# A four-layer attention kernel: hops between engines recounted in its static order, zeroing and folding moved, and products on zeros added

**Profile.** How to read it: one execution, slowest core, us unless ns; L and a number is a source line. 1 busy time by engine, 2 the same in 40 slices (tenths; PEclk the granted TensorE clock), 3 DMA queues, 4 the chain that set the end, 5 groups by cost and what they waited for, 6 DMA issues and landing times.

```text
span 487.4 us, 6613 instructions
## 1 busy us (share of the span) xinstructions
PE 411.0 (84%) x2298; PEld 241.8 (50%) x2298; DVE 267.9 (55%) x668; ACT 257.3 (53%) x444; POOL 37.0 (8%) x27
## 2 busy tenths in 40 slices
PE   4887578989789889997799978988798998998885
PEld 1556445666445446544355535644354554554452
DVE  5304534455587686611597439765455466556651
ACT  2214326545356666765366745559467446456641
POOL 9921102200000000000000000000000000000000
PEclk9989869988899999999899989999999999999998
DMA  9501430060160150005100010000000000000000
GB/s 347 222 0 42 111 107 1 4 165 6 47 86 2 46 78 11 1 1 86 46 1 0 1 46 1 1 1 0 1 1 1 2 0 1 0 2 11 1 1 11
DMA packets 8928, 18.23 MB, mean 37 GB/s; under 512 B 1568, under 2 KB 6688, under 8 KB 8256
## 3 DMA queue, kind: packets, MB, share of 16 engines
q1 hardware_dynamic: 8896, 17.81, 14.0%
HBM read 11.12 MB, written 2.36 MB: 28 GB/s over the span
## 4 chain that ended last, share of the span: by engine, by line
PE 65%; DVE 11%; ACT 11%; issue 6%; DMA 3%; SPq 3%; DVEq 0%; ACTq 0%
PE ps_o L804 7%; PE ps_r L686 7%; PE ps_o L876 6%; PE ps_r L689 6%; PE ps_t L723 6%; PE ps_t L859 4%; DVE row_max L913 3%; ACT probs L1078 3%; PE ps_t L772 3%; PE ps_t L777 2%; PE ps_g L837 2%; ACT q_tiles L1092 2%; PE ps_g L845 2%; PE ps_g L848 2%; PE ps_g L841 2%
## 5 line engine op out<-in xcount | busy, mean ns | idle before, releaser
L913 DVE TENSOR_REDUCE row_max<-ps_r 128x1 f32<-128x512 f32 x132 | 87.8, 686 | 35.8 <-PE ps_r L689 30.0
L689 PE MATMUL ps_r<-k_tiles,q_tiles 128*128 128x512 f32 (+1 forms) x192 | 84.3, 468 | 18.7 <-DVE row_max L917 7.5
L1078 ACT ACTIVATE probs<-ps_t 128x1024 f32<-128x1024 f32 x66 | 67.1, 1022 | 46.3 <-PE ps_t L723 37.8
L689 PEld LDWEIGHTS ps_r<-k_tiles,q_tiles 128*128 128x128 f32 x192 | 37.8, 201 | 52.0 <-DVE row_max L913 19.8
L1178 ACT ACTIVATE probs<-biased,neg_max 128x512 f32<-128x512 f32 x64 | 46.3, 723 | 31.3 <-DVE neg_max L927 31.2
L927 DVE CUSTOM_DVE_ANT_0 biased<-ps_r,neg_mask 128x512 f32<-128x512 f32 x64 | 43.3, 688 | 30.6 <-PE ps_r L686 30.2
L723 PE MATMUL ps_t<-q_tiles,k_tiles 128*128 128x512 f32 x160 | 57.3, 440 | 2.9 <-ACT q_tiles L1092 2.7
L917 DVE CUSTOM_DVE_ANT_0 biased<-ps_r,dist_b 128x256 bf16<-128x256 f32 x64 | 25.5, 422 | 24.6 <-PE ps_r L689 23.6
L1092 ACT ACTIVATE q_tiles<-ps_t 2x512 fp32r<-2x512 f32 x48 | 28.2, 588 | 18.4 <-PE ps_t L700 17.8
L723 PEld LDWEIGHTS ps_t<-q_tiles,k_tiles 128*128 128x128 f32 x160 | 30.0, 195 | 14.8 <-ACT q_tiles L1092 4.5
L859 PE MATMUL ps_t<-w_sb,probs 128*128 128x128 f32 x256 | 34.5, 278 | 2.2 <-ACT probs L1178 2.2
(11 more groups left out here) (147 smaller groups left out, 596.5 us busy)
## 6 DMA issues: line engine op xcount, KB each, us to landing
w_sb<-rest_w SPq DMA_DIRECT2D x1, 4224.0 KB, 15.7
k_tiles<-k_dram_x SPq DMA_DIRECT2D x16, 128.0 KB, 5.2
q_tiles<-hidden SPq DMA_DIRECT2D x32, 64.0 KB
k_tiles<-k_dram SPq DMA_DIRECT2D x16, 128.0 KB, 5.0
q_tiles<-hidden SPq DMA_DIRECT2D x8, 128.0 KB
k_tiles<-ctx_n SPq DMA_DIRECT2D x4, 256.0 KB, 4.5
w_sb<-early_w SPq DMA_DIRECT2D x1, 832.0 KB, 5.7
ctx_sb<-ctx_t SPq DMA_DIRECT2D x1, 512.0 KB, 4.1
```

The source lines that it names most:

```text
L689: pe.matmul(to[:, 0:s.keys], q_tiles[:, s.b, r.hp, g.g, r.j, q], k_tiles[:, s.b, r.hp, g.g, 0:s.keys], start=True, stop=True).then_inc(row ...
L913: dve.tensor_reduce(to, src[:, 0:SK], AX.X, ALU.max, negate=True).then_inc(row_free, 1)
L1078: ins = act.activation(to.rearrange("p c j q -> p (c j q)"), flat, ACT.Exp)
```

**Timings so far.**

| what | before |
|---|---|
| median of 3 runs | 490.3 us (490.25 to 494.22) |
| the profiled execution | 489.17 us, its span 487.4 us |
| TensorE busy | 411.0 us, 84% of the span |
| VectorE busy | 267.9 us, 55% |
| ScalarE busy | 257.3 us, 53% |
| granted TensorE clock, mean | 0.962 |
| chain that ended last | TensorE 65%, VectorE 11%, ScalarE 11%, issue 6%, DMA 3% |

**Task.**

```python
x = L0(x, ctx)      # one head: softmax((x Wq)(ctx Wk)^T) (ctx Wv) + x
x = L1(x, ctx)      # 16 heads of 8: self-attention with a distance bias, norm; cross-attention
                    # to ctx, norm; silu(a) * b feed-forward of 512, norm
x = L2(x, x_ctx)    # norms, 16 heads of 8 to norm(ctx); + out Wo; x + silu(x W1) W2
x = L3(x, ctx)      # 16 heads of 64, masked softmax, Wfc, residual, norm
```

**Change tried.** The edit has six parts. (1) `at` puts a step at the same tick as its predecessor where TensorE hands over to another engine, where anything hands over to SyncE, or where both are on the same engine and the predecessor is not in `LONG`; otherwise one tick later. `SHIFT_LAG` grows by one for the layers s, x and 2, and the normalisation of the last layer moves to the tick behind its value product. (2) The products that fold the biases of the values (`fold`) leave the chain of layer s, batch 0, and stand behind the values of layer 0, batch 0. (3) The shift rows of `q_tiles` are zeroed once per layer and batch by two DMAs issued with the keys (`k_in`), not by two DMAs in each of two query moves. (4) In layer 0 VectorE adds up the four chunks of the exponentials, and TensorE multiplies the mean matrix with that sum once, where it did it with each chunk. (5) The value product of layer 0, batch 1, stands behind the projections of the keys of batch 0. (6) `keep_warm` issues 12 products of bf16 zeros (128x512) ahead of the first load, and 12 more ahead of the first row of layer s.

```diff
--- before.py
+++ after.py
@@ -118,8 +118,20 @@
 MOVED = [0, 0]
 
 
+LONG = ("silu_exp", "silu_log", "silu_recip", "q_lo", "q_split", "q_scale", "ffn_bias", "ffn_gate", "sums", "sum_log",
+        "sum_recip", "silu_product")
+
+
+def hop(before, then):
+
+
+    if before.eng == then.eng:
+        return 1 if before.name in LONG else 0
+    return 0 if before.eng == "PE" or then.eng == "SP" else 1
+
+
 def at(step, tick):
-    step.tick = max([tick] + [s.tick + (0 if s.eng == step.eng == "PE" else 1) for s in step.after])
+    step.tick = max([tick] + [s.tick + hop(s, step) for s in step.after])
     STEPS.append(step)
     step.moved = list(MOVED)
     return step
@@ -196,21 +208,22 @@
         end = chain(b, tick, first, [Step("DVE", "residual0")])
         queries = stacks(Turned("q_s", b), end, tick)
         keys = stacks(Turned("k_s", b), end, queries.tick)
+        LAST_KEYS.append(keys.tick)
         value = at(Step("PE", "v_s", after=end, b=b), keys.tick)
         scales = []
         for r in range(2):
             scales.append(at(Step("DVE", "q_scale_s", r, after=scales[-1:], full=queries, b=b), queries.tick + 1))
         queries.scales = scales
         VSREADY[b] = at(Step("ACT", "v_s_copy", after=[value], b=b), keys.tick + 3)
+        if b == 0:
+            FOLDED.append(chain(b, VSREADY[b].tick, [VSREADY[b]], [Step("PE", "fold"), Step("DVE", "fold_add")])[0])
         splits = [at(Step("DVE", "q_split_s", r, full=queries, b=b), queries.tick + 3) for r in range(2)]
         QREADY["s", b, 0] = at(Step("SP", "q_move_s", after=splits, b=b), splits[1].tick + 1)
         MOVED[b] += 1
         SPLIT_K[b] = at(Step("DVE", "k_split", turned=keys, b=b), keys.tick + 3)
         KSREADY[b] = at(Step("SP", "k_move", after=[SPLIT_K[b]], b=b), SPLIT_K[b].tick + 1)
-        end = [VSREADY[b]]
+        end = [VSREADY[b]] + FOLDED
     elif layer == "s":
-        if b == 0:
-            first = chain(b, tick, first, [Step("PE", "fold"), Step("DVE", "fold_add")])
         end = chain(b, tick, first, [Step("PE", "out_proj", "os"), Step("DVE", "residual", "bos")])
         end = norm(b, tick, end, "g1", "e1", "x")
         end = q_stacks(b, tick, end, "qx", "x", "x", "x")
@@ -252,9 +265,9 @@
     return end
 
 
-VSREADY, KSREADY, SPLIT_K, FC0 = {}, {}, {}, {}
+VSREADY, KSREADY, SPLIT_K, FC0, LAST_KEYS, FOLDED = {}, {}, {}, {}, [], []
 MOVE_TICKS, K_OUT_TICKS = 4, 2
-SHIFT_LAG = {"0": 2, "s": 3, "x": 2, "2": 2}
+SHIFT_LAG = {"0": 2, "s": 4, "x": 3, "2": 3}
 PV_LAG = {"s": 4, "x": 3, "2": 3}
 
 
@@ -298,6 +311,7 @@
         back = [VALUES3[i - 2][2]] if i >= 2 else []
         turn = at(Step("ACT", "recip_turned", i, after=[val] + back, b=s.b), 0)
         norm3 = at(Step("DVE", "normalise3", i, after=[turn], b=s.b), 0)
+        norm3.tick = turn.tick = val.tick + 1
         VALUES3[i] = (rec, val, norm3)
         last = [norm3]
         if p == PAIRS - 2:
@@ -353,6 +367,8 @@
             _vs.append(Values(_group, 1, _ti[2:4]))
         for _v in _vs:
             _t = _v.items[-1].tick + (2 if _s.layer == "0" or _g == SG - 1 and _v is _vs[-1] else PV_LAG[_s.layer])
+            if (_s.layer, _s.b) == ("0", 1):
+                _t = LAST_KEYS[0] + 1
             while _t in PV_AT:
                 _t += 1
             _v.tick = _t
@@ -413,7 +429,7 @@
 _x1, _20 = last_pv("x", 1) + 1, tick_of_row("2", 0)
 _31 = tick_of_row("3", 0)
 spread([PREP_ITEMS["keys3", c] for c in range(4)], max(tick_of_row("x", 1) + 32, PREP_ITEMS["v2"].tick + 6), _x1 - 2)
-spread([PREP_ITEMS["vals3", c] for c in range(4)], _x1, _20)
+spread([PREP_ITEMS["vals3", c] for c in range(4)], _x1, max(_20, _x1 + 40))
 spread([PREP_ITEMS["vals3", c] for c in range(4, 8)], max(_31, last_pv("2", 1)) + 2, tick_of_row("3", 1) - 6)
 spread([PREP_ITEMS["keys3", c] for c in range(4, 8)], _20, _31 - 20)
 KX = [at(Step("Pool", "k_high", turned=PREP_ITEMS["kx"]), PREP_ITEMS["kx"].tick + 1)]
@@ -510,6 +526,7 @@
         queries3 = (q3_0, q3_1)
         vals = {"s": v_s, "x": v_x, "2": v_2}
         c_sq = c_rstd = kf
+        nothing = biased[:, :, :].rearrange("p t q -> p (t q)")
         k_stack = ctx_n[:, :].rearrange("p (g n) -> p g n", g=SG)
         shift0 = k_high[0:2, 0:NQ].bitcast(F32)
         k_dram = {k: nc.dram_tensor(f"k_dram_{k}", [B, 4 * 2, HD * SG, SK], F32, kind="Internal").ap() for k in "x2"}
@@ -560,15 +577,18 @@
         q_zeroed, k_zeroed = sem("query_tiles_zeroed"), sem("key_tiles_set")
         q_moved = [[sem(f"queries_moved_{b}_{r}") for r in range(2)] for b in range(B)]
         k_out = {k: sem("keys_out_" + k) for k in "x2"}
+        q_cleared = [sem(f"shift_rows_cleared_{b}") for b in range(B)]
         k_back = [sem(f"keys_back_{b}") for b in range(B)]
+        zeros_made = sem("zeros_made")
         k_moved = [sem(f"keys_moved_{b}") for b in range(B)]
         q_lo_s = sem("low_parts_of_queries")
+        chunks_added = sem("chunks_added")
         done = {"PE": sem("steps_by_tensor"), "ACT": sem("steps_by_scalar"), "DVE": sem("steps_by_vector"),
                 "Pool": sem("steps_by_gpsimd"), "SP": sem("steps_by_sync")}
         stored = sem("stored")
         N_FIRST, N_EARLY, N_REST = 4, 2, 1
 
-        MOVED_BY = {("s", 0): 64, ("x", 0): 160, ("2", 0): 256, ("s", 1): 0, ("x", 1): 96, ("2", 1): 192}
+        MOVED_BY = {("s", 0): 64, ("x", 0): 128, ("2", 0): 192, ("s", 1): 0, ("x", 1): 64, ("2", 1): 128}
 
         def w(name):
             t, (o, n) = next((t, off[name]) for t, off in ((w1_sb, OFF1), (w2_sb, OFF2), (w3_sb, OFF3)) if name in off)
@@ -621,6 +641,10 @@
                     layer = s.args[0]
                     sp.wait_ge(k_out[layer], 16 * 2 * B)
                     sp.wait_ge(turn_full, SLOT["s" if layer == "x" else "x", b].groups[-1].t_items[-1].m + 1)
+                    for hp in range(2):
+                        nothing = k_tiles[66:68, 0, 0, :, :].bitcast(F32).rearrange("p g n -> p (g n)")
+                        sp.dma_start(q_tiles[shift_rows(hp), b, hp, :, :, :].bitcast(F32).rearrange("p g j q -> p (g j q)"),
+                                     nothing).then_inc(q_cleared[b], 16)
                     for i in range(4):
                         for again in range(2):
                             rows = slice(32 * i + 16 * again, 32 * i + 16 * (again + 1))
@@ -645,10 +669,6 @@
                         rows, gs = slice(32 * i, 32 * (i + 1)), slice(2 * r, 2 * (r + 1))
                         sp.dma_start(q_tiles[rows, b, i // 2, gs, i % 2, :].bitcast(F32),
                                      queries[rows, gs, :]).then_inc(q_moved[b][r], 16)
-                    for hp in range(2):
-                        nothing = k_tiles[66:68, 0, 0, 0:2, :].bitcast(F32).rearrange("p g n -> p (g n)")
-                        sp.dma_start(q_tiles[shift_rows(hp), b, hp, gs, :, :].bitcast(F32).rearrange("p g j q -> p (g j q)"),
-                                     nothing).then_inc(q_moved[b][r], 16)
                 elif name == "store":
                     sp.dma_start(out[:, of(b)], y[:, of(b)]).then_inc(stored, 16)
                 sp.sem_inc(done["SP"], 1)
@@ -656,7 +676,13 @@
 
         @block.tensor
         def _(pe):
+            def keep_warm(n, to):
+
+                for i in range(n):
+                    pe.matmul(to, nothing[:, 0:P], nothing[:, :], start=True, stop=True)
+
             def row(r):
+
                 g, s = r.group, r.group.slot
                 to = ps_r[:, r.n % R_BANKS, :]
                 if r.n >= R_BANKS:
@@ -665,9 +691,12 @@
                 first = r.hp == r.qt == r.j == 0
                 if first and s.layer in "sx2":
                     if s.layer == "s":
+                        if s.b == g.g == 0:
+                            keep_warm(12, to)
                         pe.wait_ge(k_moved[s.b], 32)
                     elif g.g == 0:
                         pe.wait_ge(k_back[s.b], 128 if s.layer == "x" else 256)
+                        pe.wait_ge(q_cleared[s.b], 32 if s.layer == "x" else 64)
                     half = 0 if s.layer == "s" else g.g // 2
                     pe.wait_ge(q_moved[s.b][half], MOVED_BY[s.layer, half])
                 if s.layer == "0" and first:
@@ -792,8 +821,8 @@
                     p = probs[:, v.items[0].e % RING, :, :, :]
                     for c in range(4):
                         pe.matmul(o[:, 0:SQ], vals0[:, s.b * 4 + c, :], p[:, c // 2, c % 2, :], start=(c == 0), stop=(c == 3))
-                    for c in range(4):
-                        mm = pe.matmul(o[:, SQ:2 * SQ], w("mean"), p[:, c // 2, c % 2, :], start=(c == 0), stop=(c == 3))
+                    pe.wait_ge(chunks_added, s.b + 1)
+                    mm = pe.matmul(o[:, SQ:2 * SQ], w("mean"), sums[:, SQ:2 * SQ], start=True, stop=True)
                 else:
                     high, low = g.g // 2, g.g % 2
                     for c in range(2):
@@ -880,6 +909,8 @@
                     mm = pe.transpose(o[:, SQ + qt * P:SQ + (qt + 1) * P], recip_wide[:, i % 2, qt, :], w("ident"))
```

(13 more changed lines are left out.)

**Predicted.** TensorE was taken to bound the kernel, busy 411.0 of 487.4 us. Gains of 15.5 us less 2.5 for stalls made 13 us, so 477 us was predicted, range 465 to 489 us.

**Effect.** New time over old: 0.9595, so faster.

| what | before | changed |
|---|---|---|
| median | 492.26 us (4 runs, 490.25 to 495.16) | 472.23 us (4 runs, 471.7 to 474.01) |
| ratio | | 0.9595, 95% interval 0.9528 to 0.9662 |
| span of the profiled execution | 487.4 us | 469.7 us |
| granted TensorE clock, mean | 0.962 | 0.982 |

The account below looks back on a forecast made before the run.

Parts of the forecast that it names:

- TensorE's idle time, 76 us: What a new order can win over the whole kernel, less about 6 us before the first load and 10 at the end.
- The fold, 3 us: Bias-folding products, 3.7 us of the chain, go where TensorE is busy 15.8 of 25 us; about 3 us won.
- The mean products, 1.5 us: Mean-matrix products, 1.73 us a batch, fall to a quarter: 2.6 us for two, 1.5 after VectorE's sum holds things up.
- The zeroing DMAs, 3 us: Rows waiting for the zeroing DMAs lose 4.9 us; perhaps 3 come back, since the queries' own DMAs must still land.
- The waits for the shift, 3 us: Later items behind the shift save perhaps 3 of 3.8 + 2.7 us.
- the closer chains, 4 us less 2.5 for stalls: A batch's next layer starts earlier, 4 us won; 2.5 us off for steps too early in the queue that stall it.
- the forecast's strongest way to a slower kernel: Early steps hold up TensorE and VectorE at some fifty handovers: 25 us more, about 500 us; slower by over 1%, chance 0.10.
- The last layer, 0 us: From about 325 us on, 45.9 us busy in 50 at full clock, so little idle time; nothing added.
- The zeros, 1 us: Products on zeros cost under 3 us ahead of layer s, bring full clock behind, net 1 us; first dozen fills waiting.
- The sum: Over the whole kernel, the gains come to 15.5 us, less 2.5 us for stalls: 13 us won.
- The other terms, 12 us in sum: Every term of the 13 us forecast, stalls taken off, except the 1 us for the products on zeros.
- the 4.5 us for the order: Shift waits, 3 us, and batches' next layers starting earlier, 4 us, less 2.5 us for stalls.

**Why the prediction had the direction and the range right and the gain too small.**

The main cause of the measured gain is the moved and shortened work. With the fold, the zeroing DMAs, the mean products and one value product changed alone, in the old order and with no zeros, the kernel took 478.7 us against 491.8 us, ratio 0.9717 (0.9653 to 0.9781), of the 0.9595 (0.9528 to 0.9662) that the whole change measured. The span times the mean clock, which takes out what was lost at half clock, fell by this from 470.6 to 461.1 us, and stands at 460.4 us in the whole change. So what is left, down to 472.2 us, is for the most part the clock, and it came only where the closer order and the zeros ahead of the first load stood together: moved work and order without zeros took 478.7 us (ratio 0.9740) at a mean clock of 0.966, moved work and zeros without the order 479.4 us (0.9733) at 0.968, moved work, order and the first dozen of zeros 472.0 us (0.9562) at 0.976, the whole change 472.2 us at 0.979. Each of the ratios 0.9717, 0.9733 and 0.9740 is known to about 0.009, so that order or zeros alone add nothing to the moved work is shown to within 1%, against the 1.8% that the first dozen adds once the order is there.

- **Where the gain can be found.** The forecast looked for it in TensorE's idle time, 76 us, and its low clock. Right: fewer waits gave 8.1 us of the profile's 17.7, less TensorE time 9.6 us, and only about 2.4 us of that were products that went (the mean products of both batches, 3.8 us before and 1.4 after); the rest ran at the higher clock.
- **The fold, 3 us.** The mechanism was right, the size too small. Moved alone it gave a ratio of 0.9909, 4.5 us of 493.5. It took its own 3.7 us from the stretch between VectorE's readings of the softmax sums of layer s, batch 0 and batch 1, and the clock, which stood at 0.50 from 106 to 112 us (the fold ran from 104.3 to 108.0), stayed at 1.00: that stretch fell by 8.0 us, and the new place cost 2.8. The term held the fold's own time, and not what the clock lost around it. The Trainium skill, in "TensorE: Matmul & The Clock Gate", section "What's actually happening", says that a monitor sets the clock by how busy TensorE has been recently. This trace doesn't bear it out in a simple way: the clock fell to 0.51 from 106 to 108 us while the profile shows TensorE busy for 2.00 of 2.00 us. With the fold moved alone the low clock stood behind its new place too (0.50 from 56 to 58 us), only shorter. That the fold brings the low clock is a reading of the traces: in the changed kernel without the dozen ahead of layer s, the clock stayed at 1.00 behind it.
- **The mean products, 1.5 us.** With the value product moved as well, and nothing else, the ratio was 0.9974 (0.9935 to 1.0014): not to be told from nothing. About 3.4 us of work and waits went from the first stretch, but its clock fell from 0.90 to 0.83. VectorE's sum of the four chunks takes 1.95 us, beside TensorE's value product of 1.99 us, so it holds up little. The mechanism was there and the clock took the gain back; the term left the clock out.
- **The zeroing DMAs, 3 us.** TensorE's wait for them, 4.9 us, fell to 1.8 us for the queries in the changed kernel, and to 0.7 us with the moved work alone; with the order alone it stayed at 4.9. They were not timed by themselves. An estimate by difference: of the 9.5 us of span times clock that the moved work took away, the fold moved alone gives 2.2 and the mean products with the value product 4.7, which leaves 2.6 us for them. That fits the 3 us, and doesn't show them.
- **The waits for the shift, 3 us, and the closer chains, 4 us less 2.5 for stalls.** The waits for the shift, 3.8 and 2.7 us, did vanish with the new order (a new one of 1.8 us came at another product), and stayed, at 3.1 and 2.5 us, with the moved work alone. But the order as a whole had two faces. Alone on the kernel before it gave a ratio of 0.9785 (0.9698 to 0.9872), 10.5 us of 490; on top of the moved work it gave nothing, 478.7 us with and without it. Stretch by stretch it won 4.7 us before layer s, 6.1 us around the attention of layer 2 and 4.5 in the last layer, and lost 15.3 us in between, 10.0 of them in the cross-attention of batch 1. Of these 10.0 us 6.7 are TensorE work that had moved in, 6.2 of it from the attention of layer 2, whose gain is no more than that. So the forecast's strongest way to a slower kernel, steps that come too early in the queue, is a possible reading of what is left of that loss; which step stalls whom wasn't tried, nor were the hops and the lag timed apart.
- **The last layer, 0 us.** Wrong: with the new order on top of the moved work its two stretches shrank by 2.1 and 2.4 us (69.6 to 67.6 and 71.8 to 69.5 us times clock). The forecast took a busy share of 92% for full; but TensorE waited 11.9 us for VectorE's maxima there, and 6.9 us in the changed kernel; with the moved work alone it was still 11.9. Which part of the order did it, the earlier normalisation or the hops, wasn't tried.
- **The zeros, 1 us.** This is the step that failed by most. It put their worth into the dozen ahead of layer s, because the clock stood at 0.73 there, and took the first dozen for idle filling. Measured, the dozen ahead of layer s gives nothing (472.0 us without it), and the first dozen is worth some 6.7 us in the changed kernel, between 478.7 us (ratio 0.9740) and 472.0 us (0.9562); the dozens together on the kernel before gave a ratio of 0.9969, nothing that can be told from none. The kernel's first product takes 1.12 us for 2.08 with the dozen ahead of it, in the kernel before as well. That is 1 us; the rest comes with the low stretches, which fall elsewhere, and not at the same places from one kernel to the next. The projections of the two batches take 4.87 and 5.38 us without zeros and 3.62 and 3.69 us with the first dozen only, but 4.62 and 5.38 us in the whole changed kernel, which takes no longer. The Trainium skill, same page, section "Why this matters for your kernels", advises against idle gaps between bursts of matmuls, and to warm TensorE up before one measures it. The first product, 1.12 us for 2.08, agrees with the advice to warm up. The advice against gaps would have spoken for the zeros on the kernel before too, where no run shows a gain.
- **The sum.** 13 us were forecast and 20.0 measured. The missing 7 us are the size of the clock's part: priced at 1 us, it was about half of the result, from a mean of 0.960 to 0.979. The other terms, 12 us in sum, met some 10 us of span times clock, but not one by one: the 4.5 us for the order added nothing to the moved work there, and the mean products with the value product gave more than their 1.5. So it is partly luck that the total fell well inside the range.

What stays open: why the first dozen brings the clock up with the new order and not without it (478.7 us without zeros, 479.4 us with them, in the old order), and through which waits order and moved work overlap. That the fall of the clock at a given place depends on when the work before it ran is a reading of the traces; no experiment here shifted the work and nothing else.

**What to carry to other kernels.**

Look for low-clock stretches in the granted clock and for what stood ahead of each. Here 3.7 us of tiny products were worth moving even to a place that wasn't free: their old stretch won 8.0 us and the new place cost 2.8. Don't price a filler or a reordering by one stretch of the old trace: the low stretches move with everything ahead of them, so compare kernels by the span times the clock as well as by time; it scattered by up to 6 us from one execution of the kernel before to another, so take the mean of several runs. Gains of an order and of moved work can overlap, as they did here; time them apart and together before either is given the credit.

**What the runs showed of the hardware that was not expected.**

- Twelve bf16 products of zeros that end at 5.8 us, 1.7 us before the first real product at 7.5 us, left the clock high enough for that product to take 1.12 us instead of 2.08.
- In the kernel before, 24 products of one column, with a weight load before each, ran from 104.3 to 108.0 us, and the clock stood at about 0.50 from 106 to 112 us, though the profile shows TensorE as busy 2.00 of 2.00 us throughout. Behind the same products at their new place it was low in the changed kernel (0.50 from 48 to 50 us), but 1.00 with the first dozen of zeros only.
- The same kernel's time follows its mean clock from run to run: the kernel before took 489.45 us at 0.966 and 494.66 us at 0.956, which are 471.1 and 471.2 us of span times clock. The relation is not exact: the lowest product of that comparison's 13 runs was 465.9 us.
